# A Mamba and mixture-of-experts block on eight cores: parameter loads, exponential slots, table loads and router re-placed

## The chip, the cores and the metric

The kernel runs on all 8 cores of one Trainium2 chip. Each core takes one of eight batch rows with no traffic between them. The metric is the device time of the slowest core, in microseconds, as the median of several runs.

## The reference, cut to what matters

One core computes, for its row x of 1024 tokens by D = 256:

```python
mod = silu(c) @ wmod                      # six rows: sa, ca, ga, sb, cb, gb
h = layernorm(x) * (1 + ca) + sa
proj = h @ W_in + b_in                    # x_ssm, x_gate
xc = silu(conv4(x_ssm)); B, C = split(xc @ W_bc + b_bc)
dt = softplus(xc @ W_dt + b_dt); A = -exp(A_log)
# scan over tokens, 16 states:  s = s * exp(dt * A) + (dt * xc) * B;  y = sum(s * C) + xc * D
m = layernorm(((y * silu(x_gate)) @ W_out + b_out) + h) * ln_g + ln_b
x = x + ga * m
h = layernorm(x) * (1 + cb) + sb;  xn = layernorm(h) * g + b
abel = gelu(xn @ aw1 + ab1) @ aw2 + ab2
w = softmax of the two largest of xn @ gate_w + gate_b, over 6 experts
non = (sum over e of w[e] * (gelu(xn @ ew1[e] + eb1[e]) @ ew2[e] + eb2[e]))
for i in range(4): non = non @ expm(gens[i])
g = sigmoid([abel, non] @ gc_w + gc_b)
out = x + gb * (h + abel * (1 - g) + non * g)
```

## The kernel before, in words

Tokens are taken in NC = 4 chunks of CH = 256. The program is written by hand for each engine, as one loop over 108 slots, from -16 to 91; `at(slot)` tells which chunk is in which part. Chunk c has its front part (normalisation, projection, convolution, dt, B and C) in slots 16(c-1) to 16c-1, its 16 scan steps, one a slot, in slots 16c to 16c+15, its back part (output projection, normalisations, router) in the 16 slots after, and its feed-forward from slot 16(c+1)+6 on. n is the slot's place in 16, q the same for the feed-forward, m its chunk, z the chunk before that. So slots before 0 are the lead-in, slots 0 to 63 hold the steps, and slots 64 to 91 the rest of the last feed-forwards.

A step on VectorE (`step`) is a product of dtx with B into `u_bank` (L1362), two scans of 256 tokens (L1368), and a product with C (L1374), which GpSimd adds to y (L552). Work of other parts that has its place between the two scans is in `between`. The decays of a step are two Exp on ScalarE (`decay`, L911), the spread of B and C over partitions is two matmuls (`spread`, L644), issued one slot ahead. Each engine runs its slots in order; only semaphores join them. PSUM bank `misc` is shared by the small matmuls in the order of the list `MISC`, whose places in a slot are EARLY, AMID and LATE; a use waits until the one before it is taken.

The four matrix exponentials (`exp_unit`, L617 products and L612 transposes) have 14 rounds each, a round and matrix being a unit. TensorE does a unit in the slot that `FILL` gives it, ScalarE (L867) or VectorE (L1127 to L1147) takes it in the next. `FILL` deals the 56 units out round by round, all four matrices in turn; 8 lie before slot 0. In slots 18 to 21 the four are multiplied up (`chain_round`). The weights of the feed-forward come in 16 pieces of 512 KB through two buffers `stg`; ScalarE makes scaled copies and high halves (L879, L881), GpSimd the low halves (L564). Pieces 0 and 1, the abelian second weights, are treated in slots -4 and -3, where VectorE also reduces them with the gate's column (L1156 to L1166).

The lead-in: SP queue loads x, the modulation and projection weights, then the rest in a row; ScalarE's queue issues the eight loads of generators (L837, L838) after `mod_col` (L854) and ahead of `w_inh` (L859). `mod_rows` (TensorE L594, VectorE L1096 to L1102, GpSimd L478 to L485) makes the modulation's rows for all partitions, in slots -12 to -8.

ScalarE's tables: `load_table` is a small ACTIVATE (L847) ahead of which the compiler puts a table load; Ln (L1034) gets another by itself. The router (`router`, parts 0, 1 and 2, at q = 1, 2 and 4) ranks the six logits by comparing them pairwise, in SBUF tiles `rk` and `rk2`, and `gate_in` and `mix` end a chunk at q = 3 and 4 of the next.

## Time and profile before

| what | us |
|---|---|
| runs | 482.63, 478.51, 480.19; median 480.19 |
| the profiled execution's own time | 480.82 |
| span of its slowest core, core 5 | 479.2 |
| spans of the other cores | 466.7 to 474.6 |

The profile follows one execution on core 5, from its first to its last instruction. PE is TensorE's matmuls, PEld its weight loads, DVE VectorE, ACT ScalarE, POOL GpSimd, SP the queue of loads; a q behind an engine is its sequencer. PEclk is the granted clock as a share of full speed. Busy times may overlap between engines, so they do not add up to a span. Step g of the scan starts with its own L1362: step 0 at 57.0 us, step 16 at 149.2, step 32 at 231.9, step 48 at 315.7, and the last product is done by 391.

### The profile page before, as it was taken

How to read it: one execution, taken by the hardware profiler on the slowest of the kernel's cores; microseconds unless marked ns; L12 is line 12 of the kernel's file. 1: busy time of each engine (PE TensorE's matmuls, PEld its weight loads, DVE VectorE, ACT ScalarE, POOL GpSimd, SP SyncE). 2: the span in 40 equal slices, each digit the busy share in tenths (PEclk: the TensorE clock that was granted, in tenths of full speed). 3: DMA queues.
4: the chain of work that ended last, by engine and by line, in shares of the span. 5: the costliest groups of instructions: out<-in, count | busy, mean ns of one | idle time of the engine just before them, and what ended most of it. 6: DMA issues, size and time to landing. Idle time of an engine off the chain costs nothing. (4 is left out here: it accounts for less than half of the span.)

```text
span 479.2 us, 7292 instructions; the slowest of 8 cores (466.7 to 479.2 us)
## 1 busy us (share of the span) xinstructions
PE 379.0 (79%) x2416; PEld 300.4 (63%) x2416; DVE 353.8 (74%) x619; ACT 306.4 (64%) x704; POOL 239.8 (50%) x229
## 2 busy tenths in 40 slices
PE   3098685678998678999797897776798988898992
PEld 3057564557777556778575685565576867677781
DVE  2056999944568787989999988999998998333333
ACT  1137664677998587897575889578267572284721
POOL 2004254766379554757756675496348582122400
PEclk9999795767888776888787899899879999799998
DMA  8881211313031000000000000000000000000000
GB/s 216 227 195 3 89 44 44 90 45 130 4 127 47 0 0 2 1 1 1 0 3 1 1 2 1 23 0 2 0 1 1 24 2 1 0 2 23 0 2 22
DMA packets 21825, 16.52 MB, mean 34 GB/s; under 512 B 9622, under 2 KB 18972, under 8 KB 21788
## 3 DMA queue, kind: packets, MB, share of 16 engines
q1 hardware_dynamic: 19340, 13.96, 10.9%
q10 hardware_dynamic: 2448, 2.10, 1.4%
q8 instruction: 19, 0.31, 0.3%
q14 instruction: 18, 0.15, 0.1%
HBM read 15.00 MB, written 1.05 MB: 33 GB/s over the span
## 5 line engine op out<-in xcount | busy, mean ns | idle before, releaser
L552 POOL TENSOR_TENSOR y<-y,ring 128x512 f32<-128x512 f32 x63 | 81.2, 1288 | 41.6 <-DVE ring L1374 41.4
L759 PE MATMUL hp<-xn,w1h 128*128 128x256 f16 x512 | 94.5, 296 | 9.4 <-issue 7.0
L1010 ACT ACTIVATE full<-hp,b 128x256 f32<-128x256 f32 x128 | 61.4, 479 | 51.9 <-PE hp L759 48.4
L494 POOL TENSOR_TENSOR hid<-full,hid 128x512 f16<-128x512 f32 x44 | 51.8, 1179 | 64.1 <-ACT hid L1011 64.0
L1368 DVE TENSOR_TENSOR_SCAN ring<-ring,state,u_bank 128x256 f32<-128x256 f32 x96 | 69.0, 736 | 4.4
L759 PEld LDWEIGHTS hp<-xn,w1h 128*128 128x128 f16 x512 | 52.0, 106 | 25.1 <-issue 8.4
L1011 ACT ACTIVATE hid<-hp,b 128x256 f16<-128x256 f32 x128 | 61.6, 481 | 0.0
L1362 DVE TENSOR_TENSOR u_bank<-dtx,bc_bank 128x512 f32<-128x512 f32 x64 | 44.0, 688 | 19.1 <-PE bc_bank L644 19.1
L911 ACT ACTIVATE ring<-dts,neg_a 128x256 f32<-128x256 f32 x128 | 54.9, 496 | 1.6
L759 PE MATMUL hp<-xn,w1l 128*128 128x256 f16 x256 | 54.0, 296 | 0.0
L780 PE MATMUL ep<-weh,hid 128*128 128x256 f16 x192 | 48.7, 290 | 2.3 <-DVE na L1272 2.3
L617 PE MATMUL hp<-hid 128*128 128x256 f32 x128 | 40.5, 480 | 10.4 <-ACT hid L867 6.1
L780 PE MATMUL ep<-wel,hid 128*128 128x256 f16 x192 | 48.4, 288 | 0.0
L1374 DVE TENSOR_TENSOR ring<-ring,bc_bank 128x512 f32<-128x512 f32 x64 | 44.0, 687 | 2.2
L617 PEld LDWEIGHTS hp<-hid 128*128 128x128 f32 x128 | 30.5, 245 | 19.4 <-ACT hid L867 8.7
L644 PE MATMUL bc_bank<-bcs,sel 128*128 128x256 bf16 x128 | 27.6, 301 | 15.4 <-DVE ring L1374 15.2
L1256 DVE TENSOR_TENSOR hid<-full,hid 128x512 f16<-128x512 f32 x20 | 21.2, 1064 | 20.5 <-ACT hid L1011 20.5
L784 PE MATMUL ep<-weh,hid 128*128 128x256 f16 x192 | 30.9, 287 | 0.0
L759 PEld LDWEIGHTS hp<-xn,w1l 128*128 128x128 f16 x256 | 27.1, 106 | 5.1
L564 POOL TENSOR_TENSOR w1l<-stg,w1h 128x1024 f16<-128x1024 f32 x8 | 17.1, 2132 | 24.0 <-ACT w1h L881 24.0
L1272 DVE SCALAR_TENSOR_TENSOR na<-ep,wE,na 128x256 f32<-128x256 f32 x48 | 20.9, 476 | 9.5 <-PE ep L784 9.5
L644 PEld LDWEIGHTS bc_bank<-bcs,sel 128*128 128x128 bf16 x128 | 12.6, 107 | 23.0 <-DVE ring L1374 17.9
(243 smaller groups left out, 814.4 us busy)
## 6 DMA issues: line engine op xcount, KB each, us to landing
stg<-in_L_ffn_ew_dram SPq DMA_DIRECT2D x12, 512.0 KB, 3.5
stg<-in_L_ffn_aw_dram SPq DMA_DIRECT2D x4, 512.0 KB, 8.2
xr<-in_L_attn_x_dram SPq DMA_DIRECT2D x4, 256.0 KB, 8.3
ring<-in_L_wmod_dram SPq DMA_DIRECT2D x1, 1024.0 KB, 7.8
out_dram<-nr SPq DMA_DIRECT2D x4, 256.0 KB, 2.2
ring<-in_L_wmod_dram SPq DMA_DIRECT2D x1, 512.0 KB, 5.9
ring<-in_L_attn_W_in_dram SPq DMA_DIRECT2D x1, 512.0 KB, 6.6
hid<-in_L_ffn_gens_dram ACTq DMA_DIRECT2D x2, 256.0 KB, 5.9
```

Of the source, the lines that this page charges most:

```text
L494: G.tensor_tensor(hidl[:, j % 4, mm, :], full[:, p % FULL, :, :], hidh[:, j % 4, mm, :], ALU.subtract).then_inc(s_hlo_p, 1)
L552: G.tensor_tensor(y[:, sc % 2, :, :], y[:, sc % 2, :, :], product(i), ALU.add).then_inc(s_y, 1)
L617: last = M(ex_bank[i][:, mm * D:(mm + 1) * D], xm(i, lhsT)[:, k, mm * P:(mm + 1) * P], xm(i, rhs)[:, k, :], start=(k == 0), stop=(k == KD ...
L644: last = M(bc_bank[g % 2][:, j * CH:(j + 1) * CH], sel[:, j * NS + n:j * NS + n + 1].to_broadcast([P, P]), bcs[:, c % 2, :], start=True, s ...
L759: last = M(o, wpart[:, k, ms], xpart[:, k, :], start=(i == 0), stop=(i == 5))
L780: M(bank, hs(hidh, kk), wpart[:, w0 + kk, :], start=(kk == 0 and wpart is hi_w), stop=False)
L911: A(place(g)[:, k, :], dts[:, c % 2, k, :], ACT.Exp, scale=neg_a[:, k, n:n + 1]).then_inc(s_dA, 1)
L1010: A(full[:, p % FULL, tile, :], src, ACT.Gelu, bias=b1[:, h:h + 1], scale=1.0 / WS)
L1011: last = A(hidh[:, j % 4, 2 * half + tile, :], src, ACT.Gelu, bias=b1[:, h:h + 1], scale=1.0 / WS)
L1362: V_.tensor_tensor(two(u_bank), dtx[:, c % 2, :, :], bank[:, 0:CH].unsqueeze(1).to_broadcast([P, KD, CH]), ALU.mult).then_inc(s_dbx, 1)
L1368: V_.tensor_tensor_scan(p[:, k, :], p[:, k, :], u_bank[:, k * CH:(k + 1) * CH], 0.0 if c == 0 else state[:, n, k:k + 1], ALU.mult, ALU.add ...
L1374: V_.tensor_tensor(product(g), p, bank[:, CH:2 * CH].unsqueeze(1).to_broadcast([P, KD, CH]), ALU.mult).then_inc(s_hc, 1)
```

## The change

It has five parts. First, the lead-in: the generators are loaded by SP behind the front's parameters, the small convolution parameters by ScalarE's queue, the modulation's rows move to slots 0 to 2 with their weights in `stg`, and SP waits for them (`s_row_pe`) before it issues the first two pieces and the ten feed-forward parameters that ScalarE waits for in slot 1. Pieces take slots 3 to 18, one each. Second, `ROUND_SLOTS` gives each exponential slots of its own, its second round is a transpose instead of a product, and each has semaphores of its own; 2 units lie before slot 0. Third, table sets are loaded by hand, `natural_log_exp_and_others` serving Exp and Ln. Fourth, the router's ranks lie in PSUM (`misc`), all in slot q = 1, with three small products on GpSimd. Fifth, silu, the split of B and C, the front's normalisation, the gate's product and `mix` move into `between`.

```diff
+                     (s0 + 6, AMID, "logits", c, s_rt, 7 * c + 7), (s0 + 12, LATE, "wt", c, s_wt, c + 1),
+                     (s0 + 13, EARLY, "n", c, s_na, c + 1)]
...
-        ROUNDS = [("P", 1, 0, 2, "a"), ("P", 0, 1, 3, "a"), ("P", 3, 1, 3, "v"), ("T", 3, 3, 1, "a"), ("P", 1, 3, 0, "v")]
+        ROUNDS = [("P", 1, 0, 2, "a"), ("T", 2, 2, 3, "a"), ("P", 3, 1, 3, "v"), ("T", 3, 3, 3, "a"), ("P", 3, 2, 0, "v")]
...
-        UNITS = [(rd, i) for rd in range(NR) for i in range(NROT)]
...
-        for slot, count in [(-11, 1), (-10, 1), (-6, 1), (-4, 1), (-3, 1), (-2, 2), (-1, 1)] \
-                + [(slot, 3 if slot % 3 else 2) for slot in range(NS + 2)]:
-            FILL[slot], left = FILL.get(slot, []) + left[:count], left[count:]
...
+        ROUND_SLOTS = [[2, 3, 5, 6, 7, 8, 10, 11, 13, 14, 15, 17, 18, 19],
+                       [2, 3, 4, 5, 6, 7, 9, 10, 12, 13, 14, 16, 17, 18],
+                       [-2, 1, 3, 4, 5, 6, 8, 9, 11, 12, 13, 15, 16, 17],
+                       [-2, 1, 2, 3, 4, 5, 7, 8, 10, 11, 12, 14, 15, 16]]
...
-        PIECE = [(1, 0), (1, 1), (0, 0), (0, 1), (0, 2), (0, 3), (1, 2), (1, 3)]
-        PIECE += [(0, e) for e in range(4, NJ)] + [(1, e) for e in range(4, NJ)]
-        PIECE_SLOTS = [-4, -3] + list(range(1, 9)) + list(range(10, NS))
+        PIECE = [(0, 0), (0, 1), (0, 2), (0, 3), (1, 2), (1, 3), (0, 4), (1, 0), (1, 1)]
+        PIECE += [(0, e) for e in range(5, NJ)] + [(1, e) for e in range(4, NJ)]
+        PIECE_SLOTS = list(range(3, NS + 3))
...
-                ld(s_ld_in, b_in[:], colk(a["L0_attn_b_in"]))
...
-                ld(s_ld_mod2, wmod_sb[:, :, 2 * D:6 * D], a["L0_wmod"][:, 2 * D:6 * D].rearrange("(k p) n -> p k n", p=P))
...
+                for i in (3, 2, 1, 0):
+                    ld(s_ld_gens[i], xm(i, 0), a["L0_ffn_gens"][i].rearrange("(k p) n -> p k n", p=P))
+                    ld(s_ld_gens[i], xm(i, 1), a["gens_t"][i].rearrange("(k p) n -> p k n", p=P))
+                ld(s_ld_mod2, wmod_row, a["L0_wmod"][:, 2 * D:6 * D].rearrange("(k p) n -> p k n", p=P))
...
+                sp.wait_ge(s_row_pe, 2)
                 load_piece(0)
                 load_piece(1)
...
+            def router(m, q):
+                if q == 4:
+                    g.wait_ge(s_rt, 7 * m + 7)
+                    g.wait_ge(s_rexp, m + 1)
+                    G.tensor_tensor(wE[:], wE[:], rmask[:], ALU.mult).then_inc(s_mask, 1)
+                if q == 5:
+                    g.wait_ge(s_wsum, 2 * m + 2)
+                    G.tensor_scalar(lgs[:], lgs[:], 1.0 / WS, None, ALU.mult).then_inc(s_w, 1)
+                    g.wait_ge(s_w, 2 * m + 1)
+                    G.tensor_tensor(wE[:], wE[:], lgs[:].to_broadcast([P, NT, NE]), ALU.mult).then_inc(s_w, 1)
...
+                if slot == 2:
                     mod_rows()
...
                 pe.wait_ge(s_ld_mod2, N_LD_MOD2)
+                pe.wait_ge(s_bcf, 1)
...
+                    if i < 2:
+
+                        pe.wait_ge(s_row_v, 2)
...
-                with nc.allow_non_contiguous_dma(reason="matrices, once"):
-                    act.dma_start(xm(i, 0), a["L0_ffn_gens"][i].rearrange("(k p) n -> p k n", p=P)).then_inc(s_ld_gens[i], 16)
-                    act.dma_start(xm(i, 1), a["gens_t"][i].rearrange("(k p) n -> p k n", p=P)).then_inc(s_ld_gens[i], 16)
...
-                if loads[0] == 1:
-                    act.wait_ge(s_const, 2)
-                A(warm[:], eps[:, 0:1], func).then_inc(s_warm, 1)
+
+            def load_tables(name):
+                nc.scalar.preload_act_table_set(name)
...
+            load_tables(GELU)
...
-            for i in range(NROT):
-                load_matrix(i)
-
-            act.wait_ge(s_ld_in, N_LD_IN)
+            act.wait_ge(s_ld_in, 16)
...
-                    load_table(ACT.Exp)
...
-                if n == 12 and sc is not None:
+                if n == 14 and sc is not None:
...
-                if m is not None and q == 3 or q == 11 and m is not None and slot < STEPS:
-                    load_table(ACT.Exp)
+                if slot in (-10, 9) or m is not None and q == 3 or q == 11 and m is not None and slot < STEPS:
+                    load_tables(LN)
+                if slot in (-6, 13):
+                    load_tables(TANH)
...
-                    load_table(ACT.Gelu)
+                    load_tables(GELU)
...
-                if slot == -9:
+                if slot == 1:
                     mod_rows()
...
+                    if rd == 0:
 
                         v.wait_ge(*round_taken(0, i))
-                        q_inc(V_.scalar_tensor_tensor(xm(i, 1), xm(i, 2), X2 / (X1 * SC), xm(i, 0), ALU.mult, ALU.add))
+                        V_.scalar_tensor_tensor(xm(i, 1), bank, X2 / X1 * SC, xm(i, 0), ALU.mult, ALU.add).then_inc(s_ex_q[i], 1)
...
-                        V_.scalar_tensor_tensor(xm(i, 3), xm(i, 2), X3 / (X1 * SC),
...
-                        q_inc(V_.scalar_tensor_tensor(xm(i, 3), xm(i, 3), X7 * X1 / X5, xm(i, 0), ALU.mult, ALU.add))
...
-                        q_inc(V_.scalar_tensor_tensor(xm(i, 3), xm(i, 2), (X6 - X7 * X3) / (X5 * SC), xm(i, 3),
...
-                        q_inc(V_.scalar_tensor_tensor(xdiag(i, 3), ident_k, X4 / (X5 * SC), xdiag(i, 3), ALU.mult, ALU.add))
-                        q_inc(V_.scalar_tensor_tensor(xm(i, 2), xm(i, 2), Y2 / SC, xm(i, 0), ALU.mult, ALU.add))
...
-                        q_inc(V_.scalar_tensor_tensor(xdiag(i, 2), ident_k, 1.0 / SC, xdiag(i, 2), ALU.mult, ALU.add))
...
+                        V_.scalar_tensor_tensor(xm(i, 1), bank, X7 * X1 / X5, xm(i, 0), ALU.mult, ALU.add)
+                        V_.scalar_tensor_tensor(xm(i, 3), bank, X1 * SC / X3, xm(i, 2), ALU.mult, ALU.add)\
...
+                        V_.scalar_tensor_tensor(xm(i, 0), xm(i, 2), Y2 / SC, xm(i, 0), ALU.mult, ALU.add).then_inc(s_ex_q[i], 1)
...
+                        V_.scalar_tensor_tensor(xm(i, 2), xm(i, 2), X6 / (X5 * SC), xm(i, 1), ALU.mult, ALU.add).then_inc(s_ex_q[i], 1)
+                        V_.scalar_tensor_tensor(xdiag(i, 0), ident_k, 1.0 / SC, xdiag(i, 0), ALU.mult, ALU.add).then_inc(s_ex_q[i], 1)
...
+                        V_.scalar_tensor_tensor(xdiag(i, 2), ident_k, X4 / (X5 * SC), xdiag(i, 2), ALU.mult, ALU.add)\
...
+                for j in pieces_at(slot - 1):
+                    if PIECE[j] not in ((1, 0), (1, 1)):
+                        continue
+                    e = PIECE[j][1]
+                    v.wait_ge(s_ws, j + 1)
...
+                lp = misc[:, 0:8 * NT].rearrange("p (t e) -> p t e", t=NT)[:, :, 0:NE]
+                rk2 = misc[:, 128:128 + NT * NE * NE].rearrange("p (t e o) -> p t e o", t=NT, e=NE)
+                rsum = misc[:, 224:224 + NT * NE].rearrange("p (t e) -> p t e", t=NT)
+                if q == 1:
...
+                    for dst in (lg[:], lp):
+                        V_.tensor_tensor(dst, lp, gate_b_bc[:].unsqueeze(1).to_broadcast([P, NT, NE]), ALU.add)\
+                            .then_inc(s_rt, 1)
...
-                    V_.tensor_tensor(rk2[:], other, mine, ALU.is_gt)
...
-                    V_.tensor_tensor(rk[:], rk[:], before[:].unsqueeze(1).to_broadcast([P, NT, NE, NE]), ALU.mult)
-                    V_.tensor_tensor(rk2[:], rk2[:], after[:].unsqueeze(1).to_broadcast([P, NT, NE, NE]), ALU.mult)\
...
+                    V_.tensor_tensor(rk2, other, mine, ALU.is_gt)
...
+                    V_.tensor_tensor(rk2, rk2, before[:].unsqueeze(1).to_broadcast([P, NT, NE, NE]), ALU.max).then_inc(s_rt, 1)
+                    v.wait_ge(s_rt, 7 * m + 4)
+                    V_.tensor_tensor(rk[:], rk[:], rk2, ALU.min).then_inc(s_rt, 1)
...
+                    V_.tensor_reduce(rsum, rk[:], AX, ALU.add).then_inc(s_rt, 1)
...
+                    V_.tensor_scalar(rmask[:], rsum, 1.5, None, ALU.is_lt).then_inc(s_rt, 1)
...
-                    V_.scalar_tensor_tensor(wE[:], wE[:], 1.0 / WS, lgs[:].to_broadcast([P, NT, NE]), ALU.mult, ALU.mult)\
-                        .then_inc(s_w, 1)
...
+
+                wait(v, s_gth4, 2 * m)
+                v.wait_ge(s_eo_ev, NOUT * m + 2)
+                V_.tensor_scalar(zs[:], ab[:, :, D:D1], 0.5, gcb_half[:], ALU.mult, ALU.add).then_inc(s_zs, 1)
...
-                    if m is not None and q == 1:
-                        router(m, 0)
-                    if z is not None and q == 3:
-                        gate_in(z)
+                    if m is not None and q == 5:
+                        router(m, q)
+                    if f is not None:
+                        if n == 8:
+                            silu(f)
+                        if n == (12 if f else 11):
+                            split_bc(f)
+                    if stats_at(slot - 2):
+                        normalise_front(ff)
+                    if n == 15 and sc is not None:
+                        v.wait_ge(s_gth, sc + 1)
+                        V_.scalar_tensor_tensor(sg[:], th[:], 1.0, sg[:], ALU.add, ALU.mult).then_inc(s_sg, 1)
+                    if z is not None and q == 5:
+                        mix(z)
...
+                if m is not None and q == 1:
+                    router(m, q)
...
-                if n == 14 and ff is not None:
-                    normalise_front(ff)
...
-                if m is not None and q == 2:
-                    router(m, 1)
-                if m is not None and q == 4:
-                    router(m, 2)
-                if z is not None and q == 4:
-                    mix(z)
```

ScalarE's program in the lead-in, where the loads of the generators end and the projection's weights are converted (`w_inh`); before:

```order
L837 DMA exq<-in_L_ffn_gens_dram 128x2x256
L838 DMA exq<-in_gens_t_dram 128x2x256
L837 DMA naT<-in_L_ffn_gens_dram 128x2x256
L838 DMA nr<-in_gens_t_dram 128x2x256
L859 ACTIVATE w_inh<-ring 128x1024
L860 ACTIVATE b_gh<-b_in 128x2
```

and now:

```order
L857 ACTIVATE ccol<-ccol 128x2
L859 ACTIVATE mod_col<-misc 128x4
L861 ACTIVATE w_inh<-ring 128x1024
L863 ACTIVATE b_gh<-b_in 128x2
L925 ACTIVATE th<-misc,mod_col 128x256
```

The eight loads, of which four show, are gone from between `mod_col` and `w_inh`.

VectorE's program from the last preparation to step 0 (L1362 before, L1356 now); before:

```order
L1156 TENSOR_TENSOR ring<-stg,ab 128x1024
L1158 TENSOR_REDUCE aw_col<-ring 128x4
L1161 TENSOR_TENSOR ring<-ab_bc,ab 128x256
L1163 TENSOR_REDUCE ab_bc<-ring 128x1
L1166 SCALAR_TENSOR_TENSOR wal<-stg,wah 128x4x256
L1077 TENSOR_SCALAR xin<-xr,mv_f,rs_f 128x256 x2
L1127 SCALAR_TENSOR_TENSOR hid<-hid 128x512 x2
L1127 SCALAR_TENSOR_TENSOR exq<-exq 128x512
L1169 SCALAR_TENSOR_TENSOR wal<-aw_col,wah 128x8
L1362 TENSOR_TENSOR u_bank<-dtx,bc_bank 128x512
```

and now, from `dtx` on:

```order
L366 TENSOR_TENSOR dtx<-dts,xc 128x512
L1125 SCALAR_TENSOR_TENSOR nr<-ep,naT 128x512
L1125 SCALAR_TENSOR_TENSOR exq<-ep,exq 128x512
L1356 TENSOR_TENSOR u_bank<-dtx,bc_bank 128x512
L1362 SCALAR_TENSOR_TENSOR ring<-ring,u_bank 128x256 x2
L1368 TENSOR_TENSOR ring<-ring,bc_bank 128x512
L1073 BN_STATS st_f<-xr 128x6 x2
L1076 BN_AGGR mv_f<-st_f 128x2 x2
```

The reductions with the gate's column (`ring<-stg,ab`) have left; two units' combinations (L1125) are what stands ahead of step 0.

VectorE's program in slot 7 of a chunk with a router; before, in and behind the step:

```order
L1368 SCALAR_TENSOR_TENSOR ring<-ring,state,u_bank 128x256
L1302 TENSOR_TENSOR lg<-misc,gate_b_bc 128x12
L1308 TENSOR_TENSOR rk<-lg 128x72
L1309 TENSOR_TENSOR rk<-lg 128x72
L1310 TENSOR_REDUCE lgm<-lg 128x2
L1368 SCALAR_TENSOR_TENSOR ring<-ring,state,u_bank 128x256
L1374 TENSOR_TENSOR ring<-ring,bc_bank 128x512
L1192 SCALAR_TENSOR_TENSOR xc<-th,xc 128x512
```

and now, behind that step and into the next one:

```order
L1301 TENSOR_TENSOR misc<-misc,gate_b_bc 128x2x6
L1306 TENSOR_TENSOR rk<-misc,lg 128x72
L1307 TENSOR_TENSOR misc<-misc,lg 128x72
L1308 TENSOR_REDUCE lgm<-misc 128x2
L1310 TENSOR_TENSOR lg<-misc,lgm 128x12
L1311 TENSOR_TENSOR misc<-misc,before 128x72
L1313 TENSOR_TENSOR rk<-rk,misc 128x72
L1315 TENSOR_REDUCE misc<-rk 128x12
L1317 TENSOR_SCALAR rmask<-misc 128x12
L1356 TENSOR_TENSOR u_bank<-dtx,bc_bank 128x512
L1362 SCALAR_TENSOR_TENSOR ring<-ring,state,u_bank 128x256
L1185 SCALAR_TENSOR_TENSOR xc<-th,xc 128x512
```

The ranks (`rk`, `misc`) stand in one row behind the step, and silu (`xc<-th,xc`) has moved between the scans of the next.

## Rows read from the trace of the kernel before

**Rows 1.** Windows of core 5 by stage; columns as its first row says.

```profile
core 5: us, PE busy (x) PEld busy (x) DVE busy (x) ACT busy (x) POOL busy (x), PEclk, DMA share, GB/s
0.00:57.00 57.00, 30.62 (x123) 23.49 (x124) 26.99 (x56) 21.47 (x43) 10.73 (x35) 0.98 0.62 150
57.00:91.90 34.90, 25.05 (x117) 19.84 (x115) 33.65 (x55) 20.94 (x39) 18.01 (x11) 0.77 0.17 51
91.90:149.20 57.30, 47.98 (x203) 38.01 (x202) 34.65 (x54) 50.74 (x94) 37.34 (x28) 0.74 0.26 82
149.20:231.90 82.70, 70.61 (x418) 55.00 (x417) 70.80 (x122) 64.14 (x157) 51.60 (x47) 0.76 0.01 2
231.90:315.70 83.80, 69.56 (x502) 55.29 (x502) 77.19 (x131) 62.60 (x159) 53.51 (x48) 0.87 0.01 4
315.70:390.00 74.30, 62.72 (x484) 49.93 (x484) 70.16 (x125) 47.04 (x117) 45.58 (x41) 0.93 0.01 5
390.00:479.20 89.20, 72.46 (x575) 58.83 (x574) 40.34 (x86) 39.43 (x100) 23.03 (x23) 0.94 0.02 7
```

**Rows 2.** Timeline of the lead-in: start us, us, engine, line.

```profile
10.84 0.17 ACT L854 ACTIVATE mod_col<-misc 128x4 f32<-128x4 f32 x1 [6.63 <-PE misc L811]
...
21.98 1.06 ACT L859 ACTIVATE w_inh<-ring 128x1024 f16<-128x1024 f32 x1 [10.96 <-issue]
...
27.56 5.27 PE L594 MATMUL bc_bank<-ring 128*128 128x512 f32 x8
...
32.81 0.69 DVE L1192 SCALAR_TENSOR_TENSOR xc<-th,xc 128x512 f32<-128x512 f32 x1 [0.49 <-ACT th L1039]
...
36.12 1.89 PE L679 MATMUL misc<-xc,w_dt 128*128 128x256 f32 x8
...
41.84 1.28 ACT L1034 ACT_TABLE_LOAD   x1
...
44.53 0.69 DVE L373 TENSOR_TENSOR dtx<-dts,xc 128x512 f32<-128x512 f32 x1
45.13 1.22 DVE L1156 TENSOR_TENSOR ring<-stg,ab 128x1024 f32<-128x1024 f32 x1
```

**Rows 3.** Timeline around the first step, same columns.

```profile
53.53 3.28 ACT L911 ACTIVATE ring<-dts,neg_a 128x256 f32<-128x256 f32 x8
...
56.97 0.69 DVE L1362 TENSOR_TENSOR u_bank<-dtx,bc_bank 128x512 f32<-128x512 f32 x1
...
64.22 1.89 PE L617 MATMUL ep<-nr,na 128*128 128x256 f32 x8
...
67.03 0.60 PE L612 MATMUL hp<-ident,hid 128*128 128x128 f32 x4
```

**Rows 4.** Waits from 57.0 to 149.2 us: total us, times, longest.

```profile
DVE u_bank L1362 <- PE bc_bank L644: 15.4, 6, 7.2
```

**Rows 5.** Groups of VectorE, 231.9 to 315.7 us: busy us, mean ns, idle before.

```profile
L1192 DVE SCALAR_TENSOR_TENSOR xc<-th,xc 128x512 f32<-128x512 f32 x1 | 1.5, 1534 | 0.0
...
L1309 DVE TENSOR_TENSOR rk<-lg 128x72 f32<-128x72 f32 x1 | 1.2, 1193 | 0.0
...
L1324 DVE SCALAR_TENSOR_TENSOR wE<-rsum,wE 128x12 f32<-128x12 f32 x1 | 1.2, 1168 | 2.6 <-ACT wE L1055 2.6
...
L1308 DVE TENSOR_TENSOR rk<-lg 128x72 f32<-128x72 f32 x1 | 0.2, 234 | 0.0
```

**Rows 6.** DMA issues by tile: KB each, us from issue to landing.

```profile
b<-in_L_ffn_eb_dram SPq DMA_DIRECT2D x1, 12.0 KB, 6.4
```

**Rows 7.** The chain that ended last, router of the last chunk: start, us, what.

```profile
432.65 0.18 ACT gt L1048
432.85 1.28 ACT L847
...
435.40 0.38 PE misc L715 x2
435.78 1.77 PE ep L780 x16
```

265 lines of the change are left out of this document (111 added, 154 removed).

## The prediction

> **What bounds the kernel now.** I read the windows by stage first. They show five stages with different limits [rows 1]. In the lead-in, 57.0 us, no engine is busy for more than 30.6 us: it is a chain. In chunk 0, steps 0 to 15 from 57.0 to 149.2, VectorE is full over the first seven steps (33.65 of 34.9 us) and TensorE over the last nine (47.98 of 57.3) at a granted clock of 0.74. In chunks 1 to 3 VectorE leads: 70.8 of 82.7, 77.2 of 83.8 and 70.2 of 74.3 us. In the tail, 89.2 us, TensorE does (72.5). These times are of one execution of 480.8 us, whose core spans 479.2; the median of the runs, 480.2, is 0.6 lower. I sum against 480.8.
>
> Second came the timeline of the lead-in, where the reader is to see who is late for no reason of the data. ScalarE has `mod_col` at 10.84 us and converts the projection's weights only at 21.98: 10.96 us in which its sequencer issues the generators' loads [rows 2]. VectorE has the convolution's output at 33.50 (32.81 + 0.69), and the dt product starts at 36.12, behind the modulation's rows, 5.27 us, and units of the exponentials. From `dtx` at 44.53 to step 0 at 56.97 lie 12.4 us [rows 2, 3].
>
> Third, the waits of chunk 0: VectorE waits 15.4 us, six times, for the spread of B and C [rows 4]. TensorE is in order, so what it waits for is a unit whose predecessor isn't taken yet, or a unit at a low clock.
>
> **The change, part by part.** *Lead-in.* With the eight loads off ScalarE's queue, `w_inh` can start at 10.84 + 0.17 = 11.0 us: 10.96 less. The projection's weights are the third load in both, and the small ones now ride on ScalarE's queue behind `c`. The dt product follows at once: 36.12 - 33.50 = 2.6 less. One set holds Exp and Ln, so the load before Ln goes from the chain: 1.28 less. `dtx` comes at 44.53 - 14.9 = 29.6. After it the decays of steps 0 to 3 stand on ScalarE (3.28 us [rows 3]), behind the reload of the set with Exp and Tanh, from about 30.3 on, and behind them two copies of exponential units, each half as large as `w_inh` with its 1.06 us [rows 2], 1.1 together. VectorE's program has two combinations (0.69 each) that need these copies ahead of step 0, so it starts at about 30.3 + 3.3 + 1.1 + 0.7 = 35.4, not 57.0: 21.6 us less. Had the order let step 0 go first, it would be 31; if the weights were 3 us late it would be 38.4. Both ends are kept.
>
> *What this moves into the loop.* Six of eight units of the first two rounds that were in the lead-in, and the modulation's rows on TensorE. A product unit takes 1.89 us at full clock and a transpose unit 0.60 [rows 3]. Moved in: 6 x 1.89 and 3.4 (the 5.27 us row is half at slow matmuls, which I count at full clock). Four products become transposes: 4 x 1.29 less. Net about 9.5 us of TensorE. VectorE gets the rows' arithmetic (five operations of 128x512, two copies among them, at 0.69 or less: 2.8 us), the statistics and normalisation of chunk 1 (my estimate from the same length, 1.9) and the gate's column, two products of 1.22 with reductions as long [rows 2], with the rest 6.1. ScalarE gets two pieces more (2 x 1.06 more of it), GpSimd two low halves more, where it has room [rows 1].
>
> *Steps 0 to 6.* A step is four operations on VectorE near the 0.69 us of its first [rows 3], 2.75; seven are 19.3. Exponential work there: four sets of six operations, four of 0.69 and two half as large, 3.6 with their waits, which the slots now deal out one to a slot (slots 3 to 6), and six single combinations, 18.5 together. With 2.8 and 1.9 that is 42.5 us; before it was 33.65 busy. To this I add 5 us of waits: in slots 2 and 3 each unit's round trip is TensorE, ScalarE's copy, VectorE, in a ScalarE that also waits for ten feed-forward parameters, which SP issues only after the rows' matmuls at about 36. Such a small strided load took 6.4 us to land [rows 6], so ScalarE may stand until 46 to 50, when VectorE is at step 3 with steps 0 to 5 decayed. Queued behind it are the decays from step 6, chunk 1's projection and the copies. So 47.5 us against 34.9, to 82.9.
>
> *Steps 7 to 15.* TensorE has 26 units against 24, on 47.98 busy us in 57.3: one product and one transpose more, 2.5 / 0.74 = 3.4, gives 51.4. The waits between (9.3) shrink, since each unit's predecessor was taken a slot or two before; I leave 1.7. So 53, to 136, where step 16 was at 149.2. Chunk 0 takes 100.5 us against 92.2: 8.3 more.
>
> *Chunks 1 to 3.* VectorE's small router operations come in two lengths: the same comparison takes 0.23 us in L1308 and 1.19 in L1309, and silu, the split, the gate sum and the masking L1324 are stretched in the same way [rows 5]. I read that as overlap with GpSimd's additions to y, which start when a step's product ends. In chunk 2 ten such groups, of which three stand in the rows, are 8.9 us above the shortest of their kind (in chunk 1 7.3, in chunk 3 5.8). The router moves to PSUM and its two products with `wE` to GpSimd; the others move between the scans, later after GpSimd's start. What this is worth is not shown: nothing at the least, all at the most (22 us). The likelier is about 60% of it, as one third is the router, which leaves SBUF, and the others only move. That is 4.4, 5.3 and 3.5. Chunk 1 loses 2 of it to three units more in slots 16 to 19. Table loads fall from 22 to 18, each 1.28 and a small ACTIVATE, all off the path there: I add 0.6 over three chunks. Together 3, 5 and 4 less, 12.
>
> A rule of the Trainium skill (SBUF — State Buffer, Who interferes with whom) bears on the choice: a VectorE operation with at most one SBUF input, outside its two-port modes, does not contend with GpSimd, and one with two does. By it the router alone is safe and the moved operations, with two inputs in SBUF, gain only if GpSimd happens to be still; that is rival (d). The trace agrees with it so far as L1309, with two SBUF inputs, was the stretched one, but L1308 beside it was not. On the tables, the skill's ScalarE: Activation LUTs (What ACT_TABLE_LOAD costs) puts a switch at about 2.66 us with its drain; here the next instruction starts when the 1.28 us are over, so the row decides.
>
> *Tail.* The last chunk's router holds TensorE from ScalarE's table load (432.85) to the products at 435.78 [rows 7]: 2.9 us. Now the transposed weights are wanted a slot and a half later, and products of the abelian branch fill it. Late next is ScalarE's gelu, one pair after the other, as before. I take 3; at the least 0.
>
> The sum: 480.8 - 21.6 + 8.3 - 12 - 3 = 452.5, and 452 against the median.
>
> **The rivals.** (a) The exponentials' slots work fully: VectorE's and TensorE's waits go, the granted clock holds at 0.85, and chunk 0 takes VectorE's own work, some 84 to 88 us; contended work gives 15. Then 480.8 - 21.6 - 6 - 15 - 3 = 435. For it: 15.4 us of waits [rows 4]. Against it: three engines would each be over 80% busy. (b) Chunk 0 takes back most: ScalarE's stop in slot 1 costs 8 and not part of 5, the clock over chunks 0 and 1 is 0.70, and contention stays. Then chunk 0 is +20, chunks 1 to 3 give 4: 480.8 - 21.6 + 20 - 4 - 2 = 473. For it: the clock was 0.74 to 0.77 whenever fp32 units ran densely [rows 1]. (c) Slower: TensorE's clock. Chunk 0 would have some 63 us of TensorE work at full clock and chunk 1 54 (70.61 x 0.76). If the granted clock stayed at its lower level, 0.5 of 2.4 GHz, both would last 117 / 0.5 = 234 us against 174.9: 59 more than before, less 21.6 and 12 of the others, so about 506. It decides from a mean of about 0.56, where 117 / c = 174.9 + 33; before it was 0.75. (d) The moved operations are stretched between the scans as behind them, and only the router gains: L1309 and L1324 are each 1.0 us over their short forms [rows 5], with a third 2.5 in chunk 2 and no more in the others, less the 2 in chunk 1, so 5 in all: 480.8 - 21.6 + 8.3 - 5 - 3 = 459.5. For it: GpSimd is busy 50 to 55 of some 83 us [rows 1], so there is little time that is free of it. Against it: its additions begin with the product's end, and the scans give them time to pass.
>
> **How the numbers follow.** My forecast (445 to 457) has 0.45, (a) 0.17, (d) 0.18, (b) 0.14, (c) 0.03, and 0.03 is for a wait I did not see that ends near no change. The range of 8 in 10 takes in (d), most of (a) and part of (b): 437 to 469. A measurement of this kernel tells 1% or more from no change. Faster by over 1% are all cases but (c), the last one, and a little of (b): 0.92; within 1% 0.04; slower 0.04.
>
> **What would show it.** Right: step 0 at 34 to 37 us, `w_inh` at 11; step 16 at 131 to 141; chunk 2 at 79; no ScalarE table load before Ln; router operations all near 0.2 us; TensorE not idle before the last router's transposes. Wrong: step 0 later than 40 (the weights' landing, or the copies); VectorE waiting over 10 us in slots 2 to 6 for ScalarE's parameters; a granted clock under 0.65 in chunk 0; silu and the gate sum as long as before between the scans; chunk 2 above 82.

## The result, and the profile after

The changed kernel takes 489.3 us (median of 4 runs, 485.6 to 494.0), the kernel before 481.4 beside it. The ratio is 1.014, 95% interval 1.009 to 1.019: it is slower by 1.4%, where I had forecast 452 us, with a chance of 0.92 for faster and 0.04 for slower. Over the cores of the profiled execution the median span is 484.4 us, before 471.1. Some executions are a few per cent longer, in which cores of one die show a lower granted clock: medians of runs here are over all executions, ratios over the others alone (for e11_b_between these are three of six), and e7_nocol and e14_p2_router, with five such of six and two of four, have no ratio.

The windows of core 5, in the columns of [rows 1], cut at steps 0, 7, 16, 32, 48 and 63:

```profile
core 5: us, PE busy (x) PEld busy (x) DVE busy (x) ACT busy (x) POOL busy (x), PEclk, DMA share, GB/s
0.00:39.90 39.90, 21.17 (x72) 15.35 (x72) 13.06 (x34) 18.04 (x37) 3.78 (x22) 1.00 0.61 155
39.90:92.00 52.10, 30.23 (x139) 23.32 (x139) 40.92 (x68) 25.40 (x51) 26.67 (x22) 0.77 0.25 59
92.00:145.60 53.60, 39.57 (x207) 31.89 (x205) 44.82 (x59) 46.80 (x85) 34.87 (x22) 0.97 0.25 84
145.60:237.40 91.80, 64.14 (x426) 51.29 (x426) 67.77 (x121) 65.08 (x156) 56.38 (x52) 0.88 0.05 15
237.40:320.40 83.00, 67.89 (x502) 54.02 (x502) 72.64 (x130) 59.98 (x153) 55.48 (x51) 0.91 0.01 4
320.40:388.20 67.80, 56.36 (x447) 45.47 (x448) 60.85 (x120) 40.54 (x98) 40.67 (x39) 0.95 0.02 5
388.20:482.80 94.60, 77.03 (x613) 62.07 (x611) 43.25 (x89) 45.18 (x114) 29.81 (x29) 0.94 0.02 7
```

The lead-in is 17 us shorter (57.0), chunk 0 13.5 longer (92.2), chunk 1 9.1 longer (82.7), chunk 2 0.8 shorter. Two cuts of [rows 1] lie elsewhere: 91.9 is the start of step 6, while step 7 starts at 94.5, and 390.0 is the end of the last product, while step 63 starts at 386.6. Cut as here, steps 0 to 6 took 37.5 us before (52.1 now), steps 7 to 15 54.7 (53.6), and from step 48 to the end it was 163.5 (162.4). The clock explains neither chunk: it is nowhere lower than before (0.74 to 0.77 in [rows 1]), and TensorE is busy for less. VectorE has 17.4 us more work in chunk 0, 85.7 against 68.3, and in chunk 1 is busy for 3.0 less, while the chunk lasts 9.1 longer. So chunk 0 holds more work, and chunk 1 waits.

The lead-in, beside [rows 2, 3] (start, us, engine, line; what ended the idle time):

```profile
12.17 0.17 ACT L859 ACTIVATE mod_col<-misc 128x4 f32<-128x4 f32 x1 [7.51 <-PE misc L821]
12.24 1.05 ACT L861 ACTIVATE w_inh<-ring 128x1024 f16<-128x1024 f32 x1
...
24.42 3.75 PE L689 MATMUL misc<-xc,w_dt 128*128 128x256 f32 x8 [5.89 <-DVE xc L1185]
...
29.83 2.08 PE L694 MATMUL misc<-xc,w_bc 128*128 128x256 f32 x4 [1.66 <-ACT th L952]
...
34.74 0.69 DVE L366 TENSOR_TENSOR dtx<-dts,xc 128x512 f32<-128x512 f32 x1
...
39.92 0.69 DVE L1356 TENSOR_TENSOR u_bank<-dtx,bc_bank 128x512 f32<-128x512 f32 x1
```

The 11 us of queued loads are gone, as forecast. But the dt product takes 3.75 us where it took 1.89 [rows 2], and the product for B and C 2.08 where it took 1.13.

Chunk 0, slots 1 to 3, the longest stall of the kernel but one:

```profile
52.16 1.09 PE L667 MATMUL misc<-ident,xin 128*128 128x128 f32 x4 [5.17 <-DVE xin L1082]
...
53.35 0.20 ACT L889 ACTIVATE gcb_half<-gcb_half 128x1 f32<-128x1 f32 x1 [12.59 <-DMA b<-in_L_ffn_eb_dram]
...
56.46 0.57 ACT L870 ACTIVATE na<-ep 128x512 f32<-128x512 f32 x1
...
57.08 3.78 PE L627 MATMUL ep<-nr,na 128*128 128x256 f32 x8 [3.83 <-ACT na L870]
...
66.15 0.84 ACT L934 ACTIVATE xs<-misc,b_in 128x256 f32<-128x256 f32 x2 [7.85 <-PE misc L681]
...
70.48 0.69 DVE L1356 TENSOR_TENSOR u_bank<-dtx,bc_bank 128x512 f32<-128x512 f32 x1
```

ScalarE stands 12.6 us for the feed-forward's parameters; the copy `na` is queued behind, TensorE's unit behind that, and step 4 starts 17 us after step 3 (53.25).

The other stall is new and lies in chunk 1, from step 20 to 21:

```profile
166.92 1.06 ACT L883 ACTIVATE weh<-stg 128x1024 f16<-128x1024 f32 x1
...
168.05 2.12 POOL L570 TENSOR_TENSOR wel<-stg,weh 128x1024 f16<-128x1024 f32 x1 [7.70 <-ACT weh L883]
...
170.41 0.70 POOL L469 TENSOR_TENSOR rs_b<-rs_b,neg_half 128x2 f32<-128x2 f32 x1
...
171.14 2.77 DVE L1225 SCALAR_TENSOR_TENSOR res<-xr,mv_b,rows 128x256 f32<-128x256 f32 x2 [3.83 <-POOL rs_b L469]
172.29 1.33 POOL L564 TENSOR_TENSOR h1l<-th,h1h 128x512 f16<-128x512 f32 x1
...
173.68 0.61 PE L681 MATMUL misc<-h1l,w_inh 128*128 128x256 f16 x2 [7.50 <-POOL h1l L564]
...
175.61 0.84 ACT L934 ACTIVATE xs<-misc,b_in 128x256 f32<-128x256 f32 x2 [5.72 <-PE misc L681]
...
178.12 1.06 ACT L870 ACTIVATE hid<-hp 128x512 f32<-128x512 f32 x2
...
179.24 1.11 PE L622 MATMUL hp<-ident,hid 128*128 128x128 f32 x4 [3.67 <-ACT hid L870]
...
184.24 0.69 DVE L1356 TENSOR_TENSOR u_bank<-dtx,bc_bank 128x512 f32<-128x512 f32 x1 [7.12 <-PE bc_bank L654]
```

Read downward it is one chain: a weight piece in slot 18, its low half on GpSimd, the statistics' root and the input's low half behind it in GpSimd's order, TensorE and ScalarE waiting for these in turn, then the copy and unit of an exponential that still runs in slot 19, and last the spread.

VectorE's groups, chunk 2 first (answering to [rows 5]), then steps 7 to 15:

```profile
L1194 DVE TENSOR_TENSOR bcf<-bcf,bcs 64x256 f32<-64x256 f32 x1 | 1.6, 1551 | 0.0
...
L1196 DVE CAST bcs<-bcf 64x256 bf16<-64x256 f32 x1 | 1.2, 1168 | 0.0
...
L1185 DVE SCALAR_TENSOR_TENSOR xc<-th,xc 128x512 f32<-128x512 f32 x1 | 0.7, 731 | 0.0
...
L1307 DVE TENSOR_TENSOR misc<-misc,lg 128x72 f32<-128x72 f32 x1 | 0.2, 230 | 0.0
...
L1155 DVE TENSOR_REDUCE aw_col<-full 128x4 f32<-128x1024 f32 x2 | 2.4, 1220 | 0.1
L1153 DVE TENSOR_TENSOR full<-stg,ab 128x1024 f32<-128x1024 f32 x2 | 2.4, 1220 | 0.0
...
L1158 DVE TENSOR_TENSOR full<-ab_bc,ab 128x256 f32<-128x256 f32 x1 | 2.2, 2205 | 0.0
L1163 DVE TENSOR_TENSOR wal<-aw_col,wah 128x8 f16<-128x8 f32 x1 | 1.9, 1853 | 0.0
```

The comparison that took 1193 ns takes 230 in PSUM, and silu fell from 1534 to 731 in this chunk on this core. The split's operations still stretch. Silu itself is longer than before in chunk 0, 2.23 us where it took 1.33, beside a weight piece's low half on GpSimd:

```profile
96.22 2.14 POOL L570 TENSOR_TENSOR wel<-stg,weh 128x1024 f16<-128x1024 f32 x1
96.69 2.23 DVE L1185 SCALAR_TENSOR_TENSOR xc<-th,xc 128x512 f32<-128x512 f32 x1
```

### The profile page after: what moved, and what is told of

The parts are those of the page before. It is cut to its first block and busy times, and to the rows that moved or that the text cites. A ratio compares the mean times of both kernels' runs of the same rounds, so it can differ in the third digit from the quotient of the medians.

```text
span 492.2 us, 7236 instructions; the slowest of 8 cores (478.8 to 492.2 us)
## 1 busy us (share of the span) xinstructions
PE 367.3 (75%) x2400; PEld 290.1 (59%) x2400; DVE 343.8 (70%) x613; ACT 301.2 (61%) x688; POOL 247.6 (50%) x237
## 5 line engine op out<-in xcount | busy, mean ns | idle before, releaser
L769 PE MATMUL hp<-xn,w1h 128*128 128x256 f16 x512 | 93.7, 294 | 13.1 <-issue 9.9
L558 POOL TENSOR_TENSOR y<-y,ring 128x512 f32<-128x512 f32 x63 | 82.7, 1313 | 32.4 <-DVE ring L1368 32.1
L489 POOL TENSOR_TENSOR hid<-full,hid 128x512 f16<-128x512 f32 x44 | 51.4, 1171 | 71.7 <-ACT hid L1012 71.5
L1362 DVE TENSOR_TENSOR_SCAN ring<-ring,state,u_bank 128x256 f32<-128x256 f32 x96 | 69.5, 738 | 4.4
L1356 DVE TENSOR_TENSOR u_bank<-dtx,bc_bank 128x512 f32<-128x512 f32 x64 | 44.0, 688 | 26.5 <-PE bc_bank L654 26.4
L912 ACT ACTIVATE ring<-dts,neg_a 128x256 f32<-128x256 f32 x128 | 54.7, 497 | 1.6
L769 PE MATMUL hp<-xn,w1l 128*128 128x256 f16 x256 | 53.4, 294 | 0.0
L790 PE MATMUL ep<-weh,hid 128*128 128x256 f16 x192 | 47.7, 286 | 3.4 <-DVE na L1265 2.2
L790 PE MATMUL ep<-wel,hid 128*128 128x256 f16 x192 | 47.5, 285 | 0.0
L1249 DVE TENSOR_TENSOR hid<-full,hid 128x512 f16<-128x512 f32 x20 | 22.2, 1115 | 26.3 <-ACT hid L1012 26.3
L654 PEld LDWEIGHTS bc_bank<-bcs,sel 128*128 128x128 bf16 x128 | 11.8, 103 | 35.1 <-DVE ring L1368 30.1
L627 PE MATMUL hp<-hid 128*128 128x256 f32 x112 | 29.8, 415 | 1.8 <-ACT hid L870 1.8
L794 PE MATMUL ep<-weh,hid 128*128 128x256 f16 x192 | 30.4, 283 | 0.0
L627 PEld LDWEIGHTS hp<-hid 128*128 128x128 f32 x112 | 22.7, 212 | 5.5 <-ACT hid L870 2.2
```

The lines of the kernel that those rows point to most:

```text
L489: G.tensor_tensor(hidl[:, j % 4, mm, :], full[:, p % FULL, :, :], hidh[:, j % 4, mm, :], ALU.subtract).then_inc(s_hlo_p, 1)
L558: G.tensor_tensor(y[:, sc % 2, :, :], y[:, sc % 2, :, :], product(i), ALU.add).then_inc(s_y, 1)
L627: last = M(ex_bank[i][:, mm * D:(mm + 1) * D], xm(i, lhsT)[:, k, mm * P:(mm + 1) * P], xm(i, rhs)[:, k, :], start=(k == 0), stop=(k == KD ...
L769: last = M(o, wpart[:, k, ms], xpart[:, k, :], start=(i == 0), stop=(i == 5))
L790: M(bank, hs(hidh, kk), wpart[:, w0 + kk, :], start=(kk == 0 and wpart is hi_w), stop=False)
L794: last = M(bank, hs(hidl, kk), hi_w[:, w0 + kk, :], start=False, stop=(kk == nk - 1))
```

## The experiments

All edit the changed kernel except e11, e12, e13 and e15, which edit the kernel before. Stages are medians over eight cores of the profile; "end" is step 48 to the last instruction. Those of e1_ffn are over cores 4 to 7: on its cores 0 to 3 the granted clock in chunk 0 is 0.71 or 0.72, on the others 0.87 to 0.89.

| kernel | us | ratio to before (95%) | lead-in | chunk 0 | 1 | 2 | end |
|---|---|---|---|---|---|---|---|
| before | 480 | 1 | 54.0 | 91.7 | 83.4 | 84.3 | 157.6 |
| changed | 489.3 | 1.014 (1.009 to 1.019) | 38.9 | 104.8 | 92.9 | 83.0 | 163.6 |
| e1_ffn | 490.5 | 1.014 (1.010 to 1.018) | 38.5 | 104.2 | 93.7 | 81.2 | 163.6 |
| e2_units | 484.3 | 1.008 (1.003 to 1.012) | 38.5 | 102.2 | 87.9 | 82.5 | 163.5 |
| e3_pieces | 492.1 | 1.026 (1.024 to 1.028) | 38.2 | 111.0 | 87.5 | 83.9 | 163.8 |
| e4_router | 492.4 | 1.024 (1.014 to 1.034) | 37.9 | 105.7 | 95.2 | 84.0 | 163.4 |
| e5_t1 | 489.0 | 1.011 (1.005 to 1.018) | 39.1 | 100.8 | 92.1 | 83.1 | 163.5 |
| e6_behind | 499.9 | 1.038 (1.033 to 1.044) | 38.4 | 110.1 | 95.5 | 86.5 | 164.5 |
| e7_nocol | 492.1 | | 38.3 | 99.6 | 94.7 | 83.0 | 163.5 |
| e8_t1units | 480.6 | 0.998 (0.993 to 1.002) | 38.4 | 98.6 | 87.9 | 81.8 | 163.6 |
| e9_p2 | 474.0 | 0.990 (0.982 to 0.998) | 39.0 | 100.7 | 82.5 | 83.9 | 163.6 |
| e10_p17 | 477.0 | 0.987 (0.983 to 0.992) | 38.3 | 98.4 | 87.7 | 81.2 | 163.6 |
| e11_b_between | 473.9 | 0.983 (0.977 to 0.990) | 54.1 | 90.9 | 81.1 | 83.0 | 156.4 |
| e12_b_tables | 479.6 | 0.999 (0.996 to 1.002) | 54.2 | 90.3 | 80.7 | 85.3 | 162.0 |
| e13_b_router | 480.2 | 0.996 (0.990 to 1.002) | 54.5 | 90.5 | 79.6 | 84.5 | 160.3 |
| e14_p2_router | 474.9 | | 38.6 | 100.5 | 85.8 | 84.3 | 162.2 |
| e15_b_all | 477.4 | 0.996 (0.993 to 0.999) | 55.5 | 91.4 | 81.2 | 84.6 | 160.3 |
| e16_p17b | 475.0 | 0.990 (0.986 to 0.994) | 38.3 | 101.5 | 83.4 | 82.8 | 163.5 |

**e1_ffn.** ScalarE's parameters in slot 12.

```diff
-                if slot == 1:
+                if slot == 12:
                     act.wait_ge(s_ld_ffn, N_LD_FFN)
```

> The changed kernel with ScalarE's wait for the ten feed-forward parameters, and the two small copies behind it, in slot 12 instead of slot 1; nothing else. Theory A (stops of engines that work in order cost the gain): ScalarE stood 11.1 us for these parameters; step 4 comes 5 to 9 us earlier (step 3 to step 4 under 10 us instead of 16.6), chunk 0 shrinks by as much, and the whole is 482 to 485 against 489.3. Rival B (what stands behind it is late anyway: the rounds of the exponentials, each a trip from TensorE over ScalarE and back): step 4 moves by under 3 us and the time stays at 487 to 490.

Rival B: step 3 to 4 stays at 16.6 us, and chunk 0 at 104.2. The wait was not removed but renamed, and `na` starts 15.2 us after step 0 (here at 38.46) instead of 16.5:

```profile
51.82 0.57 ACT L925 ACTIVATE th<-misc,mod_col 128x256 f32<-128x256 f32 x1 [11.72 <-PE misc L667]
...
53.64 0.61 ACT L870 ACTIVATE na<-ep 128x512 f32<-128x512 f32 x1
```

L667 transposes chunk 1, whose normalisation the change had moved to slot 2, behind the modulation's rows.

**e2_units.** Matrices 0 and 1 end two slots earlier.

```diff
-        ROUND_SLOTS = [[2, 3, 5, 6, 7, 8, 10, 11, 13, 14, 15, 17, 18, 19],
-                       [2, 3, 4, 5, 6, 7, 9, 10, 12, 13, 14, 16, 17, 18],
+        ROUND_SLOTS = [[2, 3, 5, 6, 7, 8, 10, 11, 12, 13, 14, 15, 16, 17],
+                       [2, 3, 4, 5, 6, 7, 9, 10, 11, 12, 13, 14, 15, 16],
```

> The changed kernel with the last rounds of two exponentials earlier: matrix 0 ends in slot 17 instead of 19, matrix 1 in slot 16 instead of 18, so that no unit stands beside the products of the chain from slot 18 on, but for the last two of the others. Theory A: the stall from step 20 to 21 (18.4 us, before 5.4) is a chain of trips of the last units behind the convolution's copies; it falls under 10, chunk 1 shrinks by 6 to 9, the whole is 481 to 484. Rival B (the denser slots 11 to 16 stall instead, since the sum of trips is the same): chunk 0 grows by what chunk 1 loses, 487 to 491. Rival C (GpSimd, behind the pieces' low halves in slots 16 to 18, holds it): step 20 to 21 stays at 14 or more.

Theory A in direction, though each of its numbers is missed by a little: step 20 to 21 falls from 18.4 to 11.8 us (forecast under 10), chunk 1 by 5.0 (6 to 9), the time by 5 to 484.3. Alone this is not clear of noise, as the intervals of the two ratios overlap. The denser slots cost nothing.

**e3_pieces.**

```diff
-        PIECE_SLOTS = list(range(3, NS + 3))
+        PIECE_SLOTS = sorted(list(range(3, NS)) + [6, 9, 12])
```

> The changed kernel with the pieces of the feed-forward's weights in slots 3 to 15, two each in slots 6, 9 and 12, instead of one each in slots 3 to 18. Rival C of the run before: GpSimd no longer stands behind a piece's low half in slots 16 to 18, the stall from step 20 to 21 falls under 10, chunk 1 shrinks by 6 to 9 and the whole is 481 to 485. Theory A: the last units and their copies hold the spread of B and C, so chunk 1 shrinks by under 3, chunk 0 grows by 0 to 3, and the whole stays at 487 to 491.

Rival C is nearly right about the stall (10.2 us, chunk 1 5.4 shorter) and both are wrong about the price: chunk 0 grows by 6.2. So two causes hold step 21, the last units and the last pieces.

**e4_router.** The router, gate and `MISC` places of the kernel before.

```diff
-                     (s0 + 6, AMID, "logits", c, s_rt, 7 * c + 7), (s0 + 12, LATE, "wt", c, s_wt, c + 1),
-                     (s0 + 13, EARLY, "n", c, s_na, c + 1)]
+                     (s0 + 6, AMID, "logits", c, s_rt, 5 * c + 1), (s0 + 11, EARLY, "wt", c, s_wt, c + 1),
+                     (s0 + 11, AMID, "n", c, s_na, c + 1)]
```

> The changed kernel with the router, the gate and the end of a chunk as before: ranks in SBUF in three parts on VectorE, none of it on GpSimd, the transposed weights, the biases' product, the turn and the rotation at their old places, mix behind the step. Theory A (router and gate now come a slot or more later, through GpSimd, and cost in the tail): the tail shrinks by 3 to 5 us to that of before, chunk 3 by 1 to 3, VectorE's small operations are stretched again (2 to 3 us in chunk 2, hidden), the whole is 483 to 486. Rival (the contention avoided by the router is worth what I forecast): 491 to 494.

Not theory A: the end is as long as in the changed kernel (163.4), and chunks 1 and 2 grow by 3.3 together. The time is the rival's, but the interval is wide. VectorE is busy in chunks 1, 2 and 3 for 71.7, 76.6 and 65.8 us (medians over the cores, chunk 3 to the start of step 63), where the changed kernel has 67.9, 72.9 and 60.6: with the router goes all that the change had taken off VectorE there.

**e5_t1 and e8_t1units.** e1_ffn's edit, and chunk 1's normalisation a slot earlier; e8 with e2_units.

```diff
-                    if stats_at(slot - 2):
+                    if slot == 1 or stats_at(slot - 2) and slot != 2:
                         normalise_front(ff)
```

> The changed kernel with ScalarE's feed-forward parameters in slot 12 and the normalisation of chunk 1 on VectorE between the scans of step 1 instead of step 2, so ahead of the modulation's rows. Theory A2 (with the parameters out of the way ScalarE stood 11.7 us for the transposes of chunk 1, which stand behind that normalisation; this wait takes the place of the other, and the two copies of exponentials queued behind it hold TensorE): ScalarE's longest wait in slots 1 to 3 falls under 7 us, step 3 to step 4 falls from 16.6 to 9 to 12 us, chunk 0 by 4 to 7, the time is 482 to 486. Rival B2 (chunk 0 is VectorE's own work, 85.7 of 104.7 us on core 4, which has to be done in any order): the stall wanders, chunk 0 falls by under 2 and the time stays at 487 to 490.

> The edits of e5_t1 and of e2_units together in the changed kernel. If both act on different stalls, they add up: e2_units took 5 us (489.3 to 484.3), this 4 to 7 more, 478 to 481, level with the kernel before. If they share one, 483 to 485.

In e5_t1 ScalarE's wait for the transposes falls to 7.71 us, beside one of 8.3 for a product (L681) behind them; step 3 to 4 falls to 12.5, chunk 0 by 4.0: A2 in the stage, if a little short of its numbers, though alone it hardly shows in the time (0.3 us; its interval holds 3 either way). e2_units took 5.0, and both together take 8.7, to 480.6, level with before: they act on different stalls.

**e6_behind.** The moved operations behind the step again.

```diff
-                        if n == 8:
-                            silu(f)
...
-                    if z is not None and q == 5:
-                        mix(z)
...
+                    if n == 7:
+                        silu(f)
...
+                if z is not None and q == 4:
+                    mix(z)
```

> The changed kernel with silu, the split of B and C, the normalisation of chunks 2 and 3, the sum of the gate and mix behind the step again and a slot earlier, where they stood before (the gate's sum in slot 14 of 16). If the places between the scans are what costs chunks 2 and 3 and the tail: chunk 3 and the tail shrink by 2 us or more together. If they are what gained: VectorE's busy time rises by 2 to 4 us a chunk, and the time by 2 to 6, 491 to 495. If neither, as VectorE's stretch is hidden by other waits: within 1.5 us of the changed kernel.

More than the largest forecast: 10.6 us slower. The places between the scans are worth something. VectorE's busy time rises by 0.7, 2.6 and 4.4 us in chunks 1 to 3, but by only 0.2 in chunk 0, which grows by 5.3: operations that stretch again are not the whole of it. The run does not part the place from the slot, which is one earlier here.

**e7_nocol.** The gate's column is summed over 2 of 256 columns.

```diff
-                    V_.tensor_reduce(aw_col[:, 4 * e:4 * e + 4, :], aw_tmp, AX, ALU.add).then_inc(s_aw, 1)
+                    V_.tensor_reduce(aw_col[:, 4 * e:4 * e + 4, :], aw_tmp[:, :, 0:2], AX, ALU.add).then_inc(s_aw, 1)
```

> The changed kernel with the gate's column of the abelian weights and bias summed over 2 of its 256 columns: six of VectorE's operations of chunk 0 become small, 7.5 us of its work in slots 10 to 13; nothing else. Rival B2 (VectorE's work bounds chunk 0): chunk 0 falls by 5 to 8 us and the time to 481 to 485. Theory A2 (trips between engines bound it): the step from 12 to 13 falls, but chunk 0 by under 3, since TensorE's units stand behind it.

Chunk 0 falls by 5.2 us for 6.6 of VectorE's work taken away (I had expected 7.5), 1.8 of which chunk 1 takes back. So work on VectorE is a second cause in chunk 0, beside the trips. The 481 to 485 of rival B2 was not seen: the times are 489.7 to 506.3.

**e9_p2, e10_p17, e16_p17b.** e8_t1units with the last piece out of slot 18. In e9_p2 all sixteen pieces come a slot earlier; in the two others one slot takes two.

```diff
-        PIECE_SLOTS = list(range(3, NS + 3))
+        PIECE_SLOTS = list(range(2, NS + 2))              # e9_p2
+        PIECE_SLOTS = sorted(list(range(3, NS + 2)) + [14])  # e10_p17; e16_p17b: [8]
```

> e8_t1units with all sixteen pieces a slot earlier, in slots 2 to 17 instead of 3 to 18. Theory C2 (with units and parameters mended, the 11.6 us from step 20 to 21 are GpSimd's: the low half of the last piece waits 5.0 us for ScalarE's copies, which wait for the chain's products; behind it stand the statistics' root and the low half of the projection's input, for which TensorE waits 6.9): step 20 to 21 falls to 5 to 8, chunk 1 by 3 to 6, and the time is 475 to 478 against 480.6. Rival (the first piece isn't landed by slot 2 and ScalarE stops there): chunk 0 grows by 2 to 5, the time stays at 479 to 482.

> e8_t1units with the pieces in slots 3 to 17, two of them in slot 14. Theory C2: the same fall from step 20 to 21 to 5 to 8 us without a piece in slot 2, chunk 0 longer by 0 to 2, the time 476 to 479. Rival D (e3_pieces lost 6 us in chunk 0 to its doubled slots, so one doubled slot costs 2 or more, and what is saved at step 20 is waited for elsewhere): 480 to 483.

> e10_p17 with its doubled piece in slot 8 instead of 14, ahead of the column's sums. If the 9.2 us from step 16 to 17 in e10_p17 come from the doubled piece: they fall to 5 or 6, chunk 1 to 82 to 84 as in e9_p2, chunk 0 stays at 98 to 100, the time 471 to 474. If a doubled piece costs its 4 us wherever it stands: 475 to 478.

In e9 step 20 to 21 takes 8.1 us, chunk 1 is 5.4 shorter than in e8 and the time 474.0, faster than before. Over the cores the gain on e8 is smaller, 2.4 us in the median span (472.4 to 470.0), as chunks 0 and 2 are 2.1 longer each, the first as its rival had it. The rest of the 6.6 us lies in the slowest core: e8's core 1 took 105.4 us for chunk 0 at a granted clock of 0.72, and no core of e9 more than 100.9. GpSimd has no piece before the same low half:

```profile
160.66 0.69 DVE L1356 TENSOR_TENSOR u_bank<-dtx,bc_bank 128x512 f32<-128x512 f32 x1
162.04 1.15 POOL L564 TENSOR_TENSOR h1l<-th,h1h 128x512 f16<-128x512 f32 x1
...
163.24 0.61 PE L681 MATMUL misc<-h1l,w_inh 128*128 128x256 f16 x2 [4.09 <-POOL h1l L564]
...
168.90 0.70 DVE L1356 TENSOR_TENSOR u_bank<-dtx,bc_bank 128x512 f32<-128x512 f32 x1 [1.82 <-PE bc_bank L654]
```

A doubled piece costs 3 to 4 us wherever it stands: 9.2 from step 16 to 17 in e10, where e8 has 5.0, and in e16 13.0 from 10 to 11 (e8 10.1). All three beat the kernel before, and their intervals overlap.

**e11_b_between.** The kernel before with the moved places alone.

```diff
+                        if n == 8:
+                            silu(f)
+                        if n == (12 if f else 11):
+                            split_bc(f)
+                    if n == 15 and ff is not None:
+                        normalise_front(ff)
...
+                    if z is not None and q == 5:
+                        mix(z)
```

> The kernel before with silu, the split, the normalisation of chunks 1 to 3, the gate's sum and mix between the scans, nothing else of the change (lead-in, exponentials, tables and router as before). In the changed kernel these places were worth 10 us (e6_behind). If that is contention avoided, it holds here too: VectorE's stretch in chunks 1 to 3 falls by 4 to 8 us, the time by 3 to 8, 472 to 477. If it was the order against the other engines in the changed kernel alone: within 2 us of the kernel before, or slower.

The time holds: 473.9 us, 1.7% faster. The reason given for it does not. VectorE is busy in chunks 1 to 3 for 70.0, 75.1 and 63.1 us, before for 70.9, 76.7 and 63.1 (medians over the cores): 2.5 less, not 4 to 8, and in chunk 0 for 4.6 more. Silu is 794 ns in chunk 2 on core 5 (1534 in [rows 5]), but 1547 in chunk 1, and the gate's sum is 1.49 us on every core there, where it took 0.66. What does go is waiting in chunk 0: VectorE waited 3.6 us for silu's input and 1.9 to 2.3 for the normalisation's, and a slot later it waits for neither. And chunk 1 is shorter only where the granted clock is higher: 77.4 to 80.8 us at 0.94 to 0.98 on cores 0 to 3, 81.4 to 84.4 at 0.76 to 0.79 on cores 4 to 7, where the kernel before has 81.4 to 84.5 at 0.76 or 0.77 on all eight. So the places gain 8 us, but not by less work for VectorE, and what share of it is the clock's stays open.

**e12_b_tables and e13_b_router.** The kernel before with hand-loaded tables alone, and with router, gate and their places alone.

```diff
                     A(th[:], th[:], ACT.Ln, bias=1.0).then_inc(s_sp, 1)
-                    load_table(ACT.Exp)
...
+                    load_tables(LN)
```

> The kernel before with only its table loads written by hand: one set for Exp and Ln, so one load less in each chunk's dt and in the lead-in. If hand loads are harmless, as I forecast (0.6 us in the loop and 1.3 in the lead-in): 1 to 3 us faster, 477.5 to 480, and steps 48 to 63 with the tail stay at 156 to 158 us. If they cost the end: that sum rises to 160 or more and the time to 483 to 486.

> The kernel before with only the router in PSUM and partly on GpSimd, the gate's parts and the later places of the transposed weights, the biases' product, the turn and the rotation. Forecast's reason (the router leaves SBUF, its operations shrink, the tail gains 3): 475 to 478, steps 48 to 63 with the tail 153 to 156. Rival (the trips over GpSimd and the later places cost the end): that sum 160 to 164, the time 482 to 487.

Neither shows in the time. Both shorten chunk 1 (by 2.7 and 3.8) and both lengthen the end (by 4.4 and 2.7). In e13 VectorE is busy for 5.1, 3.2 and 2.1 us less in chunks 1, 2 and 3 (medians over the cores), more than e11 saved, and waits instead; chunk 2 on core 5:

```profile
DVE u_bank L1376 <- PE bc_bank L654: 4.2, 2, 3.7
DVE lgs L1340 <- POOL wE L519: 2.8, 1, 2.8
```

**e14_p2_router and e15_b_all.** e9_p2 with e4's router; and the kernel before with tables, router and places: the change without its lead-in, pieces and exponential slots.

> e9_p2 (parameters, normalisation of chunk 1, units and pieces mended) with the router, the gate and their places as before. If they cost the end: steps 48 to 63 with the tail fall from 163.6 to 157 to 160 and the time from 474 to 469 to 472. If they gain in the chunks as e4_router showed (3 us, within its interval): 475 to 479.

> The kernel before with hand-loaded tables, the router in PSUM with its places, and the places between the scans: the whole change but the short lead-in, the pieces' slots and the exponentials' slots. If the parts add up (8.0 of the places, 2.0 of the router, 0.4 of the tables): 469 to 471. If the lower clock at the end goes with router and tables: steps 48 to 63 with the tail 160 to 163 us and 473 to 476; if it goes with the lead-in: 156 to 158 there.

In e14 the router put back changes nothing in the time (474.9, e9 474.0): chunk 1 grows by 3.3 and the end shrinks by 1.4. The parts do not add up: places alone give 0.983, all three 0.996, and the end is 160.3 in place of 156.4.

## Why the prediction was wrong, step by step

*The lead-in* (35.4, measured 38.9, and 39.9 on core 5). The chain was right and its sum 3.5 to 4.5 too small, just outside the upper bound of 38.4. On core 5 `mod_col` came 1.3 later, the dt product took 1.9 more and the product for B and C 0.95 more than in the kernel before.

*Steps 0 to 6* (47.5, measured 52.1). What I took for the first seven steps of the kernel before, 34.9 us, were its first six; seven take 37.5. ScalarE stood until 53.4, not 46 to 50. That it held things was right, but not that it was the cause: e1_ffn showed a wait for chunk 1's transposes of almost the same end behind it. I had counted chunk 1's normalisation as 1.9 us of VectorE and had not asked who waits for it. *Steps 7 to 15* (53, measured 53.6) agree, though not for the reason given: VectorE has 44.8 us of work and TensorE 39.6, where I had 51.4 for TensorE. The gate's column cost 9.4 us where I had 6.1: L1158 and L1163 take 2.2 and 1.9. Chunk 0 came to 104.8 against 100.5.

*Chunks 1 to 3* (12 less) is the step that failed: I took work that leaves VectorE for time. The size of the saving was right, its source and its worth wrong. VectorE was busy in chunks 1, 2 and 3 (to step 63) for 67.8, 72.6 and 60.9 us on core 5, 13.6 less together than in the same stretches before. It came from the router, not two thirds of it from the moved operations: over the cores (medians) the changed kernel saves 9.3 us, e4, with the router back, nothing, e13, with the router alone, 10.4 and no time, and e11, with the moved places alone, 2.5 and 8 us of time. And "VectorE leads" held only while what feeds it was early. Chunk 1 got the chain around step 20, 9.5 us more instead of 3 less; e2, e8 and e9 took out 10.4 us of its 92.9 by moving two exponentials' last rounds and the pieces. I had priced "three units more in slots 16 to 19" at 2 us and had not followed GpSimd's program in slots 16 to 18, where the pieces now ended. In chunk 2 on core 5 VectorE's waits grew by 3.8 of the 4.6 us saved, the spread's from none to 5.4:

```profile
DVE u_bank L1356 <- PE bc_bank L654: 5.4, 2, 3.2
```

What was right of it: the places between the scans are worth 8 us in e11, and taking them back costs 10.6 in e6. But rival (d)'s reason, that the moved operations stay stretched, holds too. On core 5 silu takes 2.23, 1.53 and 0.73 us in chunks 0 to 2 (before 1.33, 1.53 and 1.53); in chunk 2 it is 1.3 on three other cores, and in the kernel before it was 0.68 on four. The gate's sum takes 4.6 us over the four chunks, before 4.5. The long ones have a GpSimd operation beside them, in either place. By the Trainium skill (SBUF — State Buffer, Who interferes with whom), an operation with two SBUF inputs contends with a GpSimd operation that reads SBUF; silu, the gate's sum and the split's L1194 (1551 ns) have two, and the trace agrees. The cast L1196 has one input in SBUF and took 1168 ns, where it takes 290 in the lead-in of the same trace; the rule would keep it apart from GpSimd unless the cast runs in a two-port mode, which no run here tests. (d)'s price for the router, 5 us, was not seen either: it gives 0.996 alone (e13).

*Chunk 3 and the tail* (7 less, measured 6.0 more from step 48 on over the cores, 1.1 less on core 5, from which the forecast was summed). The end takes 157.6 us in the kernel before and 156.4 in e11, and 160.3 to 164.5 in every other kernel. The mean over the cores of (1 - PEclk) times the stage's length, from step 48 on, is 4.2 us before, 3.8 in e11, and 8.4, 8.0, 7.8 and 10.6 in e12, e13, e15 and the changed kernel, so most of the 6.0 goes with the clock. The same shows within one kernel: before, core 5 took 163.5 us there with a PEclk of 0.93, the other seven 156.7 to 157.7 at 0.98 or 0.99; in e12 cores 4 and 6 took 158.2 at 0.98, the other six 161.2 to 163.6 at 0.93 to 0.95. So the rows I summed from held the long end already. In the tail of e13 on core 2 the clock has a dip, where the kernel before reads 1.00 in the same stretch:

```profile
405.00:411.00 6.00, 3.85 (x26) 3.17 (x25) 1.48 (x3) 3.35 (x8) 0.00 (x0) 0.82 0.00 0
411.00:417.00 6.00, 6.00 (x36) 4.48 (x35) 1.63 (x9) 2.69 (x8) 1.16 (x1) 0.61 0.00 0
417.00:423.00 6.00, 5.56 (x42) 4.43 (x41) 1.32 (x4) 5.31 (x15) 2.32 (x2) 1.00 0.01 3
```

That tail takes 92.7 us against 89.8, and its router's first operation comes behind the dip. What decides whether and where the clock dips stays open. It needs no part of the change, as core 5 of the kernel before has it; with tables or router (e12, e13) most or all cores have it, in e11 none.

Of the rivals, (b) was nearest in its place, a chunk 0 that takes most back (13 us, where it had 20), but its clock of 0.70 was not seen (0.87 over chunk 0), and it had chunks 1 to 3 give 4 us. (a) and (c) are refuted. The lead-in of e9 is 15 us shorter than before, and its time is that of e11 without it: the gain is taken back by chunk 0 (9.0 longer) and the end (6.0). The median spans over the cores are 470.0 us for e9, 464.9 for e11 and 471.1 before.

## What to carry to other kernels

A saving on the busiest engine is worth its time only where what feeds that engine stays early: here 10.4 us less work for VectorE gave nothing (e13), and 8 us came without such a saving (e11). So price each moved instruction by who waits behind it on its own engine, GpSimd and the load queue too. When a wait is removed, look up which semaphore would have ended next in the same program: here it lay within 2 us of the first. Try the parts of a large change alone, as one part here gave 1.7% and the whole lost 1.4%.

## What the runs showed of the hardware

The same eight fp32 matmuls of the dt product took 1.89 us in the kernel before and 3.75 in the changed one, on all eight cores, after TensorE had waited 5.89 us. The granted clock of that stretch, first core 4, then core 5:

```profile
23.00:28.00 5.00, 3.61 (x8) 2.36 (x8) 0.58 (x3) 1.87 (x6) 0.83 (x1) 0.59 0.86 217
```

```profile
24.40:28.20 3.80, 3.75 (x8) 2.51 (x8) 0.58 (x3) 0.68 (x2) 0.99 (x1) 1.00 0.76 191
```

The time is that of the lower level (1.2 GHz) in both, though the record of core 5 says the upper one. The unit behind the stall of slot 3 (3.78 us for 1.89), after 3.83 us of waiting, has a recorded clock of 0.50. So behind each of these waits another 1.9 us went to the slower matmuls.

A comparison of 128x72 with both inputs in SBUF takes up to five times as long when a GpSimd operation runs beside it, and one with an input in PSUM does not. First the kernel before, then the changed one, core 5:

```profile
270.92 1.18 POOL L494 TENSOR_TENSOR hid<-full,hid 128x512 f16<-128x512 f32 x1 [3.73 <-ACT hid L1011]
271.00 1.19 DVE L1309 TENSOR_TENSOR rk<-lg 128x72 f32<-128x72 f32 x1
```

```profile
358.46 1.16 POOL L489 TENSOR_TENSOR hid<-full,hid 128x512 f16<-128x512 f32 x1
358.50 0.23 DVE L1306 TENSOR_TENSOR rk<-misc,lg 128x72 f32<-128x72 f32 x1
```

In the changed kernel and in e13 these comparisons take 0.23 us in every chunk on every core.
